# Last mixture of experts: results added to the output rows in memory by indirect DMAs

**Profile.** One profiled execution on the slowest core, in us unless ns is written; L12 is line 12 of the kernel. 1 busy time (PEld: TensorE's weight loads), 2 busy tenths in 40 slices (PEclk: granted clock), 3 DMA queues, 4 the chain that ended last, 5 costly groups with the idle time before them and its releaser, 6 DMA issues. The chain is left out here.

```text
span 2586.6 us, 29133 instructions
## 1 busy us (share of the span) xinstructions
PE 2012.8 (78%) x8195; PEld 1107.0 (43%) x8195; DVE 1469.9 (57%) x3116; ACT 729.1 (28%) x2620; POOL 787.7 (30%) x675
## 2 busy tenths in 40 slices
PE   4662588949498777498889999998768499599875
PEld 4662356527253222233344545444336254345443
DVE  8882696312467888687754586677532603812622
ACT  3531000113137888122220334345013100110121
POOL 0777100030304776477600163366210100000011
PEclk9997798969799999699999999999879799799987
DMA  6330510254344777577702000000054600010254
GB/s 94 78 82 4 190 49 29 98 167 160 113 140 141 219 215 190 159 210 210 174 26 63 9 1 1 1 1 1 0 185 166 167 0 0 23 45 0 83 182 149
DMA packets 141621, 247.42 MB, mean 96 GB/s; under 512 B 50637, under 2 KB 68911, under 8 KB 140250
## 3 DMA queue, kind: packets, MB, share of 16 engines
q0 software_dynamic: 51104, 113.76, 16.1%
q1 hardware_dynamic: 80174, 117.17, 14.8%
q10 hardware_dynamic: 10230, 15.14, 1.8%
HBM read 193.92 MB, written 52.01 MB: 95 GB/s over the span
## 5 line engine op out<-in xcount | busy, mean ns | idle before, releaser
L942 POOL DMA_INDIRECT x_slots<-xn,pos_i x40 | 48.1, 1203 | 816.1 <-ACT xn L1012 455.8
L558 PE MATMUL bank<-iota,ones 128*128 128x512 f32 (+1 forms) x200 | 93.0, 591 | 155.2 <-DVE x L1120 35.4
L1646 PE MATMUL bank<-pv,w 128*125 128x512 f32 x352 | 186.0, 644 | 15.9 <-DVE pv L1676 15.6
L2001 DVE TENSOR_REDUCE mxp<-bank 125x1 f32<-125x500 f32 (+1 forms) x240 | 123.5, 582 | 122.1 <-PE bank L1870 122.1
L1982 POOL TENSOR_TENSOR psum_k<-psum_k,pT 125x1250 f32<-125x1250 f32 x64 | 170.8, 2695 | 58.4 <-ACT pT L1964 58.3
L140 POOL DMA_INDIRECT edge_table<-rec,pos_i x157 | 153.8, 979 | 107.0 <-DVE pos_i L432 57.4
L1471 PE MATMUL bank<-q,wT 125*128 x528 | 144.1, 391 | 52.8 <-DVE prod L1485 42.2
L1452 ACT ACTIVATE prod<-prod 128x64 f32<-128x64 f32 x704 | 171.0, 244 | 41.2 <-DVE prod L1485 39.9
L1627 POOL DMA_INDIRECT vg<-v_rows,idx x160 | 151.3, 945 | 66.4 <-issue 45.1
L2110 PE MATMUL bank<-A,xn 125*128 125x500 f32 (+1 forms) x480 | 168.4, 512 | 1.4 <-PEq L569 1.4
L1964 ACT ACTIVATE pT<-pT 125x500 f32<-125x500 f32 (+1 forms) x240 | 119.1, 546 | 153.2 <-DVE pT L2027 153.2
(11 more groups left out here) (466 smaller groups left out, 3917.9 us busy)
## 6 DMA issues: line engine op xcount, KB each, us to landing
xs<-x_slots SPq DMA_DIRECT2D x32, 512.0 KB, 8.3
y_slots<-xs SPq DMA_DIRECT2D x51, 256.0 KB, 2.1
row<-edge_keys SPq DMA_DIRECT2D x20, 512.0 KB, 5.4
x_slots<-blank SPq DMA_DIRECT2D x14, 512.0 KB, 9.4
b2b<-in_L_ffn_b_dram SPq DMA_DIRECT2D x3, 2048.0 KB, 10.5
count_matrix<-A SPq DMA_DIRECT2D x10, 610.4 KB
A<-count_matrix SPq DMA_DIRECT2D x5, 1093.8 KB
w1s<-in_L_ffn_W_dram SPq DMA_DIRECT2D x8, 512.0 KB, 10.5
```

What stands on the lines that cost most here:

```text
L558: nc.tensor.matmul(bank[:, 7, 0:cols], ones[:], iota[:, 0:cols], start=True, stop=True)
L1646: nc.tensor.matmul(y, w[:, h], pv[:, h], start=False, stop=False, skip_group_check=True).then_inc(used[h], 1)
L2001: nc.vector.tensor_reduce(mxp[:, h, t, j:j + 1], bank[0:P, bank_of("s", m, t, j, h), 0:cn], X, ALU.max).then_inc(reduced, 1)
```

**Starting point.**

| what | value |
|---|---|
| time, median of three runs (lowest to highest) | 2588.02 us (2586.74 to 2588.85) |
| time of the profiled execution | 2588.36 us |
| its span | 2586.6 us |
| busy: PE, DVE, ACT, POOL | 78%, 57%, 28%, 30% of the span |
| stores of one tile to `y_slots` in the last mixture | 14, of 256 KB each |
| SyncE's wait for the scatter at L918 in the last mixture | 25.3 us |

**Reference program.**

```python
def _L3_ffn_ref(x, Wg, bg, W1, b1, W2, b2):
    ...
    probs = jax.nn.softmax(logits, axis=-1)
    pmax = jnp.max(probs, axis=-1)
    routes = jnp.argmax(probs, axis=-1)
    xs = xf * pmax[:, None]
    out_tok = jnp.zeros_like(xf)
    for e in range(E):
        h = jax.nn.relu(xs @ W1[e] + b1[e])
        y = h @ W2[e] + b2[e]
        out_tok = jnp.where((routes == e)[:, None], y, out_tok)
    order = jnp.argsort(routes)
    return out_tok[order].reshape(b, s, d)
...
x = x + _L3_ffn_ref(_layernorm(x, axis=-1)[None], L3_ffn_Wg, L3_ffn_bg, L3_ffn_W1, L3_ffn_b1, L3_ffn_W2, L3_ffn_b2)[0]
```

**Patch.** The rows `acc`, as they are before the mixture, are stored to the output at the start of `experts`. As each tile's result is finished, GpSimd issues an indirect DMA that adds its 128 rows to the output rows named in `ids`; slots without a row have an id beyond the last row, and `bounds_check` leaves them out. It issues one for each of the 18 places, so VectorE raises `y_kept` by 18 at the end. The stores to `y_slots`, the gathers, VectorE's additions and the stores at the end are gone. `ids` is computed on 128 partitions, so some small operations have 128 in place of 125. In the part left out, operations on `g8` become the same ones on `g8_all`.

```diff
--- before.py
+++ after.py
@@ -876,8 +876,10 @@
             F2 = FF // 128
             b1T = sb("b1T", [128, NX * F2], F32, c)
             picked = sb("picked", [P, T, NX], F32, c)
-            f = sb("f", [P, 5, T, NX], F32, c)
-            g8 = sb("g8", [P, 6, NX], F32, c)
+            f_all = sb("f", [128, 5, T, NX], F32, c)
+            f = f_all[0:P]
+            g8_all = sb("g8", [128, 6, NX], F32, c)
+            g8 = g8_all[0:P]
             pos = sb("pos", [P, top, T], F32, c)
             pos_i = sb("pos_i", [P, top, T], I32, c)
             wgt = sb("wgt", [P, top, T], F32, c)
@@ -898,12 +900,12 @@
             beta_added = sem("beta_added")
             weighted, marked, out_put = sem("rows_weighted"), sem("sorted_marked"), sem("out_stored")
             if final:
-                mark = sb("mark", [P, T, NX], F32, c)
-                from_i = sb("from_i", [P, T], I32, c)
-                row = sb("row", [P, T], F32, c)
-                last_tile = sb("last_tile", [P, 2, NX], F32, c)
-            else:
-                from_i = None
+                slot = sb("slot", [128, 2, MT], F32, c)
+                mark = sb("mark", [128, 3, MT, NX], F32, c)
+                dense = sb("dense", [128, 2, NX], F32, c)
+                ids = sb("ids", [128, MT], I32, c)
+                rows_added = sem("rows_added")
+                pair_rows = out.rearrange("(u p r) d -> p u (r d)", p=P, r=2)
             rows_put, issued = dma_sem("rows_put"), sem("scatter_issued")
 
             def load_tiles(eng):
@@ -912,10 +914,16 @@
             with nc.Block() as block:
                 @block.sync
                 def _(sp):
+                    if final:
+                        for u in range(U):
+                            for rows_ in (slice(0, 112), slice(112, P)):
+                                sp.dma_start(pair_rows[rows_, u], acc[rows_, 2 * u:2 * u + 2].rearrange("p r d -> p (r d)")).then_inc(out_put, 16)
                     sp.wait_ge(rows_put, 16 * top * T)
                     v = x_slots.rearrange("(n p) d -> p n d", p=128)
                     for j in range(LOADS):
                         sp.dma_start(xs[:, 2 * j:2 * j + 2], v[:, 2 * j:2 * j + 2]).then_inc(xs_ld[j], 16)
+                    if final:
+                        return
                     v = y_slots.rearrange("(n p) d -> p n d", p=128)
                     sp.wait_ge(tiled, 1)
                     used = sp.value_load(tiles[0:1, NX:NX + 1], min_val=NX, max_val=MT - 1)
@@ -924,13 +932,6 @@
                         sp.dma_start(v[:, bass.ds(n, 1)], xs[:, bass.ds(n, 1)]).then_inc(y_stored, 16)
                     sp.wait_ge(y_stored, used * 16)
                     sp.sem_inc(all_stored, 1)
-                    if final:
-                        pair_rows = out.rearrange("(u p r) d -> p u (r d)", p=P, r=2)
-                        for u in range(U):
-                            sp.wait_ge(summed, 2 * u + 2)
-                            for rows_ in (slice(0, 112), slice(112, P)):
-                                sp.dma_start(pair_rows[rows_, u], acc[rows_, 2 * u:2 * u + 2].rearrange("p r d -> p (r d)")).then_inc(out_put, 16)
-                        sp.wait_ge(out_put, 32 * U)
 
                 @block.gpsimd
                 def _(pool):
@@ -947,10 +948,17 @@
                         pool.sem_inc(xs_ready, 2)
                     if final:
                         pool.wait_ge(marked, 1)
+                        pool.wait_ge(out_put, 32 * U)
+                        for n in range(MT):
+                            pool.wait_ge(y_kept, n + 2)
+                            nc.gpsimd.indirect_dma_start(out=out, out_offset=bass.IndirectOffsetOnAxis(ap=ids[:, n:n + 1], axis=0),
+                                                         in_=xs[:, n, :], in_offset=None, bounds_check=N - 1, oob_is_err=False, compute_op=ALU.add).then_inc(rows_added, 16)
+                        pool.wait_ge(rows_added, 16 * MT)
+                        return
                     pool.wait_ge(all_stored, 1)
                     for s in range(top):
                         for t in range(T):
-                            at = from_i[:, t:t + 1] if final else pos_i[:, s, t:t + 1]
+                            at = pos_i[:, s, t:t + 1]
                             nc.gpsimd.indirect_dma_start(out=got[:, s, t, :], out_offset=None, in_=y_slots,
                                                          in_offset=bass.IndirectOffsetOnAxis(ap=at, axis=0)).then_inc(fetched[s][t], 16)
 
@@ -964,7 +972,7 @@
                     pe.wait_ge(picked_made, 1)
                     v = picked[:].rearrange("p t e -> p (t e)")
                     nc.tensor.matmul(bank[0:P, 0, 0:T * NX], above[0:P, 0:P], v, start=True, stop=True)
-                    nc.tensor.matmul(bank[0:P, 1, 0:T * NX], ones[0:P, 0:P], v, start=True, stop=True).then_inc(ranked, 1)
+                    nc.tensor.matmul(bank[:, 1, 0:T * NX], ones[0:P, :], v, start=True, stop=True).then_inc(ranked, 1)
                     pe.wait_ge(moe_b_ld, 32 * (layer + 1))
                     nc.tensor.transpose(bank[:, 5, 0:NX * F2], b1r[:], ident[0:NX * F2, 0:NX * F2]).then_inc(b_turned, 1)
                     pe.wait_ge(tiled, 1)
@@ -1047,32 +1055,33 @@
                     else:
                         nc.vector.tensor_copy(picked[:], picks[0]).then_inc(picked_made, 1)
                     dve.wait_ge(ranked, 1)
-                    rank, total = (bank[0:P, i, 0:T * NX].rearrange("p (t e) -> p t e", t=T) for i in range(2))
+                    rank, total_all = (bank[0:lanes, i, 0:T * NX].rearrange("p (t e) -> p t e", t=T) for i, lanes in ((0, P), (1, 128)))
+                    total = total_all[0:P]
                     for e in range(NX):
-                        last = nc.vector.tensor_tensor_scan(f[:, 2, :, e], ones[0:P, 0:T], total[:, :, e], 0.0, ALU.mult, ALU.add)
+                        last = nc.vector.tensor_tensor_scan(f_all[:, 2, :, e], ones[:, 0:T], total_all[:, :, e], 0.0, ALU.mult, ALU.add)
...
                     dve.sem_inc(tiled, 1)
                     if final:
 
-                        def cut(col):
-                            return col.unsqueeze(1).to_broadcast([P, T, NX])
-
-                        for t in range(T):
-                            last = nc.vector.tensor_scalar(row[:, t:t + 1], lane[0:P], 2.0, float(t // 2 * 2 * P + t % 2), ALU.mult, ALU.add)
-                        chain(last)
-                        chain(nc.vector.tensor_tensor_scan(last_tile[:, 0], ones[0:P, 0:NX], f[:, 2, T - 1, :], 0.0, ALU.mult, ALU.add))
-                        chain(nc.vector.scalar_tensor_tensor(last_tile[:, 1], g8[:, 1], 128.0, f[:, 2, T - 1, :], ALU.mult, ALU.subtract))
-                        chain(nc.vector.tensor_tensor(mark[:], row[:].unsqueeze(2).to_broadcast([P, T, NX]), cut(last_tile[:, 0]), ALU.is_ge))
-                        chain(nc.vector.tensor_tensor(f[:, 4], mark[:], cut(last_tile[:, 1]), ALU.mult))
-                        chain(nc.vector.tensor_reduce(pos[:, 0], f[:, 4], X, ALU.add))
-                        nc.vector.tensor_tensor(from_i[:], pos[:, 0], row[:], ALU.add).then_inc(marked, 1)
+                        def by_slot(v):
+                            return v.unsqueeze(2).to_broadcast([128, MT, NX])
+
+                        def by_expert(v):
+                            return v.unsqueeze(1).to_broadcast([128, MT, NX])
+
+                        rows_of = f_all[:, 2, T - 1, :]
+                        chain(nc.vector.tensor_scalar(slot[:, 0], iota[:, 0:MT], 128.0, lane[:], ALU.mult, ALU.add),
+                              nc.vector.tensor_tensor_scan(dense[:, 0], ones[:, 0:NX], rows_of, 0.0, ALU.mult, ALU.add))
+                        chain(nc.vector.tensor_tensor(mark[:, 0], by_slot(slot[:, 0]), by_expert(g8_all[:, 4]), ALU.subtract),
+                              nc.vector.scalar_tensor_tensor(dense[:, 1], dense[:, 0], -float(N), rows_of, ALU.add, ALU.subtract))
+                        chain(nc.vector.tensor_tensor(mark[:, 1], by_expert(rows_of), mark[:, 0], ALU.is_gt),
+                              nc.vector.tensor_tensor(mark[:, 2], mark[:, 0], by_expert(dense[:, 1]), ALU.add))
+                        chain(nc.vector.scalar_tensor_tensor(mark[:, 1], mark[:, 0], 0.0, mark[:, 1], ALU.is_ge, ALU.mult))
+                        chain(nc.vector.tensor_tensor(mark[:, 2], mark[:, 2], mark[:, 1], ALU.mult))
+                        chain(nc.vector.tensor_reduce(slot[:, 1], mark[:, 2], X, ALU.add))
+                        nc.vector.tensor_scalar(ids[:], slot[:, 1], float(N), None, ALU.add).then_inc(marked, 1)
                     expert_tiles = load_tiles(dve)
                     if beta_to is not None:
                         rows_, beta, beta_ld = beta_to
@@ -1111,6 +1125,10 @@
                             nc.vector.tensor_copy(stage, xs[:, bass.ds(n + 1, 1)].rearrange("p a d -> p (a d)")).then_inc(staged, 1)
                             dve.wait_ge(y_made, n + 1)
```

(16 more changed lines are left out.)

**Effect.**

| | kernel before | kernel after |
|---|---|---|
| time, median (lowest to highest), four runs each | 2588.43 us (2586.74 to 2589.63) | 2574.91 us (2569.82 to 2580.99) |
| time and span of the profiled execution | 2588.36 us, 2586.6 us | 2580.99 us, 2579.0 us |

What follows compares the result with a forecast made beforehand. TensorE was taken to set the pace while experts run, with a serial tail of 31.2 us behind it. A tail of 10 to 11 us saves about 21 us, less 1 us for sharing: net 20 us, 2568 us, range 2561 to 2579.

Steps and rivals of the forecast that it cites:

- TensorE sets the pace, and the adds fit under it: While the experts run: TensorE busy 33.98 us of 35; thirteen earlier adds lie under it, a tile taking about 4.2 us.
- the strongest way to the other side: Adding DMAs occupying their queue over 6.5 us each back up by 32 us and more, ending near 2590 us; slower 0.08.
- the tile stores would leave the DMA engines: While the experts run: the stores of tiles, replaced by the thirteen earlier adds, no longer load the DMA engines.
- The new tail is 10 to 11 us: After the last result: five issues take about 7.5 us, last landing near 2565; 31.2 us before, so about 21 us go.
- The real add's landing, 6 to 8 us, is no longer than the four empty issues behind it: After the last result: the fourteenth add lands at 2562 to 2564 us, the last empty one near 2565 us.
- The early stores cost 1 us, by sharing with the scatter: At the start: ten stores of 2.56 MB issued while SyncE would wait 25.3 us for the scatter; 1 us charged.

**Why the prediction held in its range and missed the size of the gain.**

The prediction was 2568 us, 2561 to 2579, a gain of 20 us; the kernel took 2574.91 us, a gain of 13.5 us. The direction and the main mechanism were right; the size of the new tail (the time from the last result kept to the span's end) was wrong. Of the 6.5 us that the gain fell short of the forecast, 5.6 us are the tail, 16.1 us against 10 to 11, and 0.5 us the start of the stage. The range took these in by its width, 11 us to the slower side; no step of the prediction named them.

The main cause of the gain is that thirteen of the fourteen real adds are issued while TensorE still computes the experts, so that of the serial work behind the last result 16.1 us are left, where the kernel before had 31.2 us for its gathers, additions and stores. When all the adds were held back until the last result was kept, and nothing else was changed, the tail became 40.6 us and the kernel took 2601.19 us, slower than the kernel before (ratio 1.0044, 1.0028 to 1.0060). So it is the overlap, worth 24.5 us in the trace, and not the smaller number of steps: by themselves the eighteen adds are dearer than the ten gathers and what followed them. Even without the 7.5 us of the four empty ones that tail would be about 33.1 us, an estimate from these two numbers, and still longer than 31.2 us.

Step by step:

- *TensorE sets the pace, and the adds fit under it.* Right. From its first transpose for an expert to the last result it took 60.3 us before and 59.8 us after. Adds landed 4.6 us (median) after their issue began, the last real one after 3.0 us in a kernel that issued no empty ones, and all of them by 2.7 us after the last issue began, so they did not back up; the strongest way to the other side, fourteen adds that occupy their queue for over 6.5 us each, did not happen. (Its price was added up too low: 32 us on top of 2568 us would end near 2600 us and not 2590 us.) That the tile stores would leave the DMA engines was no relief: the mean busy share of the DMA engines while the experts ran rose from 0.53 to 0.66, at no cost to TensorE. The Trainium skill ("DMA: Bandwidth & Descriptors", "SWDGE vs HWDGE vs iDMA") lists accumulating during a DMA as work for GpSimd's software path only; the 18 adds here were issued by GpSimd's sequencer, and no run tried another.
- *The new tail is 10 to 11 us.* Wrong; it is 16.1 us, and this is the step that failed. It was put together from five issues at the gathers' pace (7.5 us), begun at once, about 2 us for the last landing, and 0.5 to 1.5 us for all that follows. Measured are 0.8 us before the first issue (2562.94 to 2563.72), 9.0 us for five issues, 1.2 us to the end of the wait, 2.6 us for GpSimd's drain and the closing semaphores (2573.9 to 2576.5), and 2.5 us to the span's end. The largest miss is the last 5.1 us, behind the wait: the 2.5 us before the span's end stood in the kernel before as well, as part of the 31.2 us that were taken to go, and the drain of 2.33 us (an instruction of GpSimd's sequencer at the end of the block), hidden before, became serial when GpSimd became the engine that ends the kernel. The next is the pace, 1.87 us in place of 1.52 us: the sum took it from gathers of 125 rows, issued in 1.22 us, and an add of 128 rows is issued in 1.56 us. It is the addition that lengthens it: without it the same DMAs were issued in 0.98 us, and the tail was 13.1 us.
- *The real add's landing, 6 to 8 us, is no longer than the four empty issues behind it.* The conclusion was right, the landing was overestimated (3.0 us). To issue, empty adds (those whose rows are all out of bounds) cost what real ones cost: with the four left out the tail was 8.6 us, 7.5 us less, and the kernel took 2565.40 us.
- *The early stores cost 1 us, by sharing with the scatter.* The size was near, 1.5 us up to the last result, and the place was wrong. The tiles' loads began 25.0 us after the stage's start, as before (25.2 us). What grew are nine register loads on TensorE's sequencer, from 9.0 to 13.1 us, behind which its fillers (matmuls whose results nothing uses) and the first expert wait. With the stores put behind the tiles' loads they took 9.6 us, and the first expert began 29.6 us after the stage's start in place of 31.8 us. Of this 1.3 us were left in the whole stage, and the median did not show it (2574.72 us).

Where the stage's start, 2461.7 to 2471.3 us in the six traces, got its spread was not pursued. The median gain and the gain within the stage (13.6 us) agree, so the result does not rest on it.

**What to carry to other kernels.**

Work that must follow the last result can be cut into pieces that follow each result, and then only the last piece is serial; but a fixed number of pieces makes the unused ones serial too, here 7.5 us of 16.1 us. When the engine that ends a kernel changes, price its own ending (wait, drain, closing semaphores; here 5.1 us behind the wait) and not only its last transfer. A transfer moved into an idle stretch of SyncE is not free if other engines load registers in that stretch: here nine such loads went from 9.0 to 13.1 us.

**What the runs showed of the hardware.**

- Register loads became slower beside more DMA traffic: nine loads of a tile count on TensorE's sequencer took 9.0 us (median of a load 778 ns) while the DMA engines were busy for a share of 0.38, and 13.1 us (median 1082 ns) at 0.83, with ten stores of 2.56 MB in all beside the scatter. With these stores moved behind the tiles' loads they took 9.6 us at 0.39. The Trainium skill ("DMA: Bandwidth & Descriptors", "Latency and other measured facts") gives a floor of about 600 ns for such a load; the shortest of these took 303 ns, so the measurement decides.
- An indirect DMA that adds was issued in 1.56 us, the same one without adding in 0.98 us; it landed 4.6 us (median) after its issue began, against 2.7 us.
- An indirect DMA whose 128 rows are all out of bounds was issued in the same 1.56 us as one with rows to add.
- The scatter of 125 rows, without bound or adding, was issued in 1.19 us, longer than the 0.98 us of the 128 rows that were written without adding. In the same trace 160 indirect gathers of 128 rows of 2 KB were issued in 0.95 us each (median), and the kernel before issued its gathers of 125 rows in 1.21 us. This points at the number of rows, which no run changed by itself.
- GpSimd's drain at the end of the block took 2.33 us, and 2.01 us with fourteen adds, when it began behind the wait for its adds; it took 16.3 us where it began with gathers still under way.
